# A routed two-layer feed-forward behind a linear-memory attention on one core: where the tile table is made, how the second weights reach their buffer, and how the first are copied

## The chip, the cores and the metric

The kernel runs on one core of a Trainium2 chip, as one program. The metric is the device time of an execution in microseconds. The profile and the trace come from one further, profiled execution. TensorE (PE in the rows; PEld its weight loads), VectorE (DVE), ScalarE (ACT), GpSimd (POOL) and SyncE (SP) each work off their own list of instructions and wait for each other through semaphores. SP and ACT issue plain DMA transfers, POOL the indirect ones.

## The reference, cut to what matters

```python
mod = (silu(c) @ wmod).reshape(32, 6, 1, 128)          # sa, ca, ga, sb, cb, gb
h = layernorm(x) * (1 + ca) + sa                       # x: 32 x 256 x 128
x = x + ga * attention(h)                              # a scan over 256 steps, memory 32 x 32
h = layernorm(x) * (1 + cb) + sb
# ffn: 8 experts, each token takes its best 2
probs = softmax(h @ Wg + bg); w, idx = top_k(probs, 2); w = w / sum(w)
y_e = gelu(h @ W1[e] + b1[e]) @ W2[e] + b2[e]          # 128 -> 512 -> 128, float32
x = x + gb * sum(w_e * y_e for e in idx)
```

The 8192 tokens make 16,384 rows of (token, expert). The kernel computes only the two chosen experts of a token.

## The kernel before

Everything is laid out in 64 chunks of 128 tokens, four chunks to a group, so 16 groups (`NG`), and there are three stages.

**Attention and routing.** A loop `for w in range(NG + 2)` on each engine. In iteration w TensorE makes the attention of group w and the router's logits of group l = w - 2 (`transposes2`, L1061, into bank 5; `values_logits`, L1076; `ranks`, L1137). DVE adds the attention's result to x (`gated`, `added`, L784 to L793), picks the two experts (`best_two`, L716), counts the rows per expert (`counted`, L738), places each row (`ranked`, `placed`, L769 to L782), and scales and shifts the second normalization's output in two passes (L757 and L767), which releases `h2_ready` for the next iteration's transposes. POOL sends every placed row to the array `routed` with indirect DMAs, eight per group (L414), so that each expert's rows lie together.

**Table.** When all 16 groups are counted, TensorE sums the counts over partitions (L1187), and DVE computes in some twenty small instructions (L918 to L943), each behind the one before it, which tile of 256 rows comes from where: the tiles are sorted by the group after which they are complete, so that early tiles can start while POOL still sends rows. Two small matmuls turn the table into a row (L1191), and DVE copies it for the engines to read (`tile_exp`, `tile_row`, L945 and L946). There are at most 71 tiles (`NTILE`).

**Tiles.** A software pipeline of one step per tile. Step n: SP loads tile n into one of eight places (`load_tile`, L353), after the transposes of tile n - 8 and after the output of tile n - 8 has left (`tile_out`, L365). TensorE transposes tile n (L1203), does the first layer of tile n - 1 (L1215 to L1217), the second of tile n - 2 (L1228 with the high part of the activations, L1232 with the low part), and transposes the output of tile n - 3 (L1241). Float32 accuracy comes from splitting every operand in a rounded high part and a remainder, so each product is three matmuls. ACT does the gelus of n - 1 (L595), their rounded copy `gh` (L600), the bias of n - 2 (L606) and the copy of the output of n - 3 to `ysb` (L613). DVE makes for tile n the rounded rows `th` and their rest `tl` (L974, L981), copies the expert's first weights, both halves in one cast of 1024 elements per partition, into one of two buffers (`W1s`, L977), the biases (L984), then the second weights of tile n - 1 (`W2s`, L960) and the rest `gl` of the gelus of n - 2 (L967). POOL scatters each output with two indirect DMAs to `y_rows` (L423), reading the destinations from the tile's own place in `tin`, and does this for tile 0 only when it has sent all rows of the routing. The outputs have four buffers (`YSLOTS`).

**Output.** SP loads the two outputs of each token back in 16 transfers of 512 KB into eight buffers, ACT and DVE weight and add them, POOL adds x, SP stores.

## Time and profile before

| | us |
|---|---|
| three timed runs | 493.69, 493.72, 496.19 |
| median | 493.72 |
| the profiled execution | 493.94 |
| its span, first to last instruction | 491.4 |
| TensorE busy in the span | 409.8 (83%) |
| DVE busy | 415.2 (84%) |
| ACT busy | 398.1 (81%) |
| POOL busy | 308.4 (63%) |

The span is what the trace covers; the execution's own time has 2.5 us more around it. The first 166 us or so are attention and routing, the tiles run from 196 to 444 us, the output stage from 451 us to the end. A busy share is an average over the three.

### The profile page before, as it was taken

What the parts mean: (1) busy time and instruction counts of PE and PEld (TensorE: products, weight loads), DVE (VectorE), ACT (ScalarE), POOL (GpSimd) and SP (SyncE); (2) the same over time, 40 slices, a digit from 0 to 9 for tenths busy, and PEclk for the clock granted to TensorE, in tenths of its full rate; (3) what the DMA queues carried; (4) which work ended last, traced back from release to release, by engine and by line L of the source; (5) the groups of instructions that cost most, each with busy time, mean ns of one, the idle gap of its engine ahead of it and who ended that gap; (6) DMA issues with size and microseconds to landing.
All of it is one profiled execution on the core that took longest, in us unless ns stands there. A gap on an engine that the chain in (4) does not pass through costs nothing.

```text
span 491.4 us, 11345 instructions
## 1 busy us (share of the span) xinstructions
PE 409.8 (83%) x3143; PEld 363.2 (74%) x3143; DVE 415.2 (84%) x1347; ACT 398.1 (81%) x959; POOL 308.4 (63%) x295
## 2 busy tenths in 40 slices
PE   8998999999999732996999999999999999991000
PEld 3566767777776621986999999999999999980000
DVE  4889999999998755793999999999999999970795
ACT  4598899899997531893999999999999999990861
POOL 0004777777777777887655565565566558885474
PEclk9999999999999955897999999999999999996555
DMA  4995211111111113314422223322322322201999
GB/s 126 265 238 139 68 50 52 52 51 51 51 53 49 57 55 102 93 40 116 129 84 86 84 76 83 89 73 83 88 78 80 86 83 72 70 12 44 405 342 243
DMA packets 56172, 50.34 MB, mean 102 GB/s; under 512 B 8441, under 2 KB 45733, under 8 KB 56112
## 3 DMA queue, kind: packets, MB, share of 16 engines
q1 hardware_dynamic: 46704, 32.22, 23.6%
q0 software_dynamic: 8640, 17.06, 10.4%
q8 instruction: 25, 0.41, 0.4%
q10 hardware_dynamic: 768, 0.36, 0.3%
q14 instruction: 35, 0.29, 0.2%
HBM read 27.16 MB, written 23.37 MB: 103 GB/s over the span
## 4 chain that ended last, share of the span: by engine, by line
PE 58%; ACT 17%; issue 9%; DVE 7%; DMA 5%; POOL 1%; SPq 1%; POOLq 0%; DVEq 0%; ACTq 0%
PE bank L1228 9%; ACT stage L595 8%; PE bank L1232 4%; PE kv L1089 4%; PE bank L1133 3%; DMA rows<-y_rows 3%; PE bank L1113 3%; PE bank L1073 3%; PE bank L1124 2%; PE kv L1215 2%; PE bank L1215 2%; PE bank L1217 2%; ACT att L606 2%; PE bank L1216 2%; PE kv L1217 2%
## 5 line engine op out<-in xcount | busy, mean ns | idle before, releaser
L423 POOL DMA_INDIRECT y_rows<-hn,arena x142 | 150.5, 1060 | 82.4 <-ACT hn L613 57.0
L414 POOL DMA_INDIRECT routed<-rows,pos x128 | 136.5, 1067 | 79.2 <-DVE pos L781 40.5
L967 DVE TENSOR_TENSOR gl<-stage,gh 128x1024 fp32r<-128x1024 f32 x71 | 86.5, 1218 | 4.3 <-ACT gh L600 4.3
L1228 PE MATMUL bank<-gh,W2s 128*128 128x256 f32 x568 | 80.5, 284 | 1.2 <-ACT hn L613 1.2
L600 ACT ACTIVATE gh<-stage 128x1024 fp32r<-128x1024 f32 x71 | 75.3, 1061 | 2.3
L1228 PEld LDWEIGHTS bank<-gh,W2s 128*128 128x128 f32 x568 | 73.9, 190 | 1.4 <-issue 1.4
L595 ACT ACTIVATE stage<-kv,bs 128x256 f32<-128x256 f32 x144 | 56.6, 474 | 9.8 <-PE kv L1217 9.3
L960 DVE CAST W2s<-W2hl 128x1024 fp32r x71 | 49.2, 693 | 13.6 <-PE bank L1232 4.7
L595 ACT ACTIVATE stage<-bank,bs 128x256 f32<-128x256 f32 x140 | 55.0, 475 | 6.0 <-PE bank L1217 5.3
L977 DVE CAST W1s<-W1hl 128x1024 fp32r x71 | 48.6, 685 | 0.9 <-issue 0.9
L1232 PE MATMUL bank<-gl,W2s 128*128 128x256 f32 x284 | 46.0, 284 | 0.0
L1215 PE MATMUL kv<-th,W1s 128*128 128x256 f32 x144 | 44.3, 308 | 1.8 <-DVE bs L984 1.8
L1215 PE MATMUL bank<-th,W1s 128*128 128x256 f32 x140 | 43.6, 311 | 0.0
L1217 PE MATMUL kv<-th,W1s 128*128 128x256 f32 x144 | 41.2, 286 | 0.0
L1216 PE MATMUL kv<-tl,W1s 128*128 128x256 f32 x144 | 40.9, 284 | 0.0
L1217 PE MATMUL bank<-th,W1s 128*128 128x256 f32 x140 | 40.4, 288 | 0.0
L1216 PE MATMUL bank<-tl,W1s 128*128 128x256 f32 x140 | 40.1, 286 | 0.0
L1232 PEld LDWEIGHTS bank<-gl,W2s 128*128 128x128 f32 x284 | 39.3, 190 | 0.1
L1203 PE MATMUL bank<-square,arena 128*128 128x128 f32 x142 | 28.2, 282 | 9.6 <-DMA arena<-routed 9.6
L974 DVE CAST th<-bank 128x256 fp32r<-128x256 f32 x71 | 29.6, 417 | 7.6 <-PE bank L1203 7.6
L606 ACT ACTIVATE att<-bank,bs 128x256 f32<-128x256 f32 x71 | 32.4, 457 | 2.5 <-PE bank L1232 2.5
L457 ACT ACTIVATE rows<-X,rs 128x128 f32<-128x128 f32 x64 | 26.3, 482 | 8.8 <-DVE rs L704 8.8
(187 smaller groups left out, 1026.7 us busy)
## 6 DMA issues: line engine op xcount, KB each, us to landing
arena<-routed SPq DMA_DIRECT2D x71, 132.0 KB
X<-in_L_attn_x SPq DMA_DIRECT2D x64, 64.0 KB, 2.4
rows<-y_rows SPq DMA_DIRECT2D x8, 512.0 KB, 7.3
stage<-y_rows SPq DMA_DIRECT2D x8, 512.0 KB, 6.7
out<-X SPq DMA_DIRECT2D x12, 256.0 KB, 6.2
y_rows<-hn,arena POOLq DMA_INDIRECT x142
W1hl<-in_L_ffn_W SPq DMA_DIRECT2D x2, 1024.0 KB, 6.7
routed<-rows,pos POOLq DMA_INDIRECT x128, 2.4
```

What stands on the lines that cost most here:

```text
L414: pool.indirect_dma_start(routed, bass.IndirectOffsetOnAxis(pos[:, n % RB, k * BC + j:k * BC + j + 1], 0), rows[:, n % RB, k, j, :], None) ...
L423: pool.indirect_dma_start(y_rows, bass.IndirectOffsetOnAxis(tin[:, j.place, h, D:D + 1].bitcast(I32), 0), ysb[:, j.place % YSLOTS, h, :], ...
L595: act.activation(g[:, b, f * TR:(f + 1) * TR], bank[2 + 2 * b + f // 2][:, f % 2 * TR:(f % 2 + 1) * TR], ACT.Gelu, bias=bs[:, j.place % 4, ...
L600: act.activation(gh[:, b, :], g[:, b, :], ACT.Copy).then_inc(S["gh_ready"], 1)
L960: dve.tensor_copy(W2s[:, b], W2hl[:, bass.ds(expert.pop(j.n) * FB, FB), :]).then_inc(S["w2_copied"], 1)
L967: dve.tensor_tensor(gl[:, b, :], g[:, b, :], gh[:, b, :].bitcast(F32), ALU.subtract).then_inc(S["gl_ready"], 1)
L977: dve.tensor_copy(W1s[:, b].rearrange("p h f -> p (h f)"), W1hl[:, bass.ds(e, 1)].rearrange("p a h f -> p (a h f)")).then_inc(S["w1_copied ...
L1215: pe.matmul(hid, w1h, th[:, b, :], start=True, stop=False)
L1216: pe.matmul(hid, w1h, tl[:, b, :], start=False, stop=False)
L1217: pe.matmul(hid, w1l, th[:, b, :], start=False, stop=True).then_inc(S["mm1"], 1)
L1228: pe.matmul(y, W2s[:, b, f, i * D:(i + 1) * D], gh[:, b, f * TR:(f + 1) * TR], start=(f == 0 and i == 0), stop=False)
L1232: ins = pe.matmul(y, W2s[:, b, f, 0:D], gl[:, b, f * TR:(f + 1) * TR], start=False, stop=(f == FB - 1))
```

## The change

In words: the table is made twice. The early one, after 14 of the 16 groups (`KNOWN`), knows the first 49 tiles (`KNOWN_TILES`); DVE makes it in iteration 15, ahead of the two passes over group 14's rows. Tile 0 is handled within iteration 16, and the routing of the last group stands between the first tile steps. The late table, of all groups, is made in pieces in front of and within DVE's tile work in steps 5 to 11. The second weights no longer pass through DVE: SP issues a DMA from `W2hl` to a ring of three `W2s` buffers, ahead of each tile load. The outputs have a ring of twelve buffers, and DVE copies each tile's destinations to a ring `idx` of 24, so that a place in `tin` is free once DVE and TensorE have read it. The first weights are copied half by a cast, half by a maximum over an axis of length one. The pads are placed 16 tiles later, the exponent of the pair weights moves behind the tiles, the output stage has seven input buffers, and POOL's loop over the outputs is written out. The diff, cut to its core (banks and buffers that only change place are left out):

```diff
-YSLOTS = 4
+YSLOTS = 12
+IDX = 2 * YSLOTS
+W2RING = 3
+W2LAG = 3
 NH = NCH // BC
-YB = 8
+YB = 7
...
+KNOWN = NG - 2
+KNOWN_TILES = 2 * KNOWN * BC * P // TR - (NE - 1)
...
-        W2s = sb("W2s", [P, 2, FB, 2 * D], F32R)
+        W2s = sb("W2s", [P, W2RING, FB, 2 * D], F32R)
...
+        ysb = [part[:, a, 2 * i:2 * i + 2, :] for part in (hn, vS, memory) for a in range(2) for i in range(BC // 2)]
+        idx = sb("idx", [P, IDX, 2], I32)
...
+        def row_of(n):
+            return (tile_row if n < KNOWN_TILES else late_row)[0:1, n:n + 1]
+
+        def expert_of(n):
+            return (tile_exp if n < KNOWN_TILES else late_exp)[0:1, n:n + 1]
+
+        def h2T_of(l):
+            return h2T if l < KNOWN else keys[:, l % 2, :]
+
+        def h2T_bank(l):
+            return bank[5] if l < NG - 1 else bank[6]
+
+        def router_bank(l):
+            return bank[6] if l < NG - 1 else bank[7]
+
+        def counts(late):
+            return bank[1][:, 2 * P:2 * P + NG * NE] if late else bank[5][:, 0:KNOWN * NE]
+
+        def table_columns(late):
+            return bank[1][0:1, 2 * P:4 * P] if late else bank[5][0:1, P:3 * P]
+
+        def y_out(engine, n):
+
+            if n >= 0:
+                engine.wait_ge(tile_out[n % YSLOTS], 32 * (n // YSLOTS + 1))
...
+                if j.n == KNOWN_TILES:
+                    sp.wait_ge(S["table_ready"], 4)
+                if 3 * SLOTS <= j.n < 3 * SLOTS + NE:
+                    put_pads(sp, (j.n - 3 * SLOTS,))
                 if j.n == whole_after(NG - 1):
                     sp.wait_ge(S["pads_in"], 16 * (NE + 1))
                 at_least(sp, S["th_ps"], j.n - SLOTS + 1)
+                at_least(sp, S["idx_ready"], j.n - SLOTS + 1)
                 settle(sp)
-
-                at_least(sp, tile_out[j.place % YSLOTS], y_left(j, SLOTS))
+                row = sp.value_load(row_of(j.n), min_val=0, max_val=PAD_ROW)
+                sp.dma_start(tin[:, j.place], tile_rows(row)).then_inc(tile_in[j.place], 16)
+
+            def copy_w2(j):
+
+                b = j.n % W2RING
+                at_least(sp, S["y_ps"], j.n - W2RING + 1)
                 settle(sp)
-                row = sp.value_load(tile_row[0:1, j.n:j.n + 1], min_val=0, max_val=PAD_ROW)
-                sp.dma_start(tin[:, j.place], tile_rows(row)).then_inc(tile_in[j.place], 16)
-            straight(NTILE, SLOTS, load_tile)
+                e = sp.value_load(expert_of(j.n), min_val=0, max_val=NE - 1)
+                sp.dma_start(W2s[:, b].bitcast(F32).rearrange("p f d -> p (f d)"),
+                             W2hl[:, bass.ds(e * FB, FB), :].bitcast(F32).rearrange("p f d -> p (f d)")).then_inc(
+                                 S[f"w2_copied{b}"], 16)
+
+            def feed(n):
+                j = n.back(W2LAG)
+                if j.exists(NTILE):
+                    copy_w2(j)
+                if n.exists(NTILE):
+                    load_tile(n)
+            sp.wait_ge(S["split_lo"], 2 * NE)
+            straight(NTILE + W2LAG, SLOTS, feed)
...
-                settle(pool)
+                pool.wait_ge(S["idx_ready"], j.n + 1)
                 for h in range(2):
                     pool.indirect_dma_start(
-                        y_rows, bass.IndirectOffsetOnAxis(tin[:, j.place, h, D:D + 1].bitcast(I32), 0),
-                        ysb[:, j.place % YSLOTS, h, :], None, bounds_check=2 * NTOK - 1, oob_is_err=False).then_inc(
-                            tile_out[j.place % YSLOTS], 16)
-            run_steps(pool, NTILE, SLOTS, put_y)
+                        y_rows, bass.IndirectOffsetOnAxis(idx[:, j.n % IDX, h:h + 1], 0),
+                        ysb[j.n % YSLOTS][:, h, :], None, bounds_check=2 * NTOK - 1, oob_is_err=False).then_inc(
+                            tile_out[j.n % YSLOTS], 16)
+            straight(NTILE, SLOTS, put_y)
...
-            for w in range(1, NG + 2):
+            for w in range(1, NG + 1):
...
+            act.preload_act_table_set("gelu_and_others")
...
-                    at_least(act, tile_out[j.place % YSLOTS], y_left(j, YSLOTS))
-                    act.activation(ysb[:, j.place % YSLOTS], bank[6 + b][:, TR:2 * TR].rearrange(
+                    y_out(act, j.n - YSLOTS)
+                    act.activation(ysb[j.n % YSLOTS], bank[6 + b][:, TR:2 * TR].rearrange(
                         "p (h d) -> p h d", h=2), ACT.Copy).then_inc(S["y_ready"], 1)
+            def routed_beside(n):
+                if n.n == 2:
+                    transposed2(NG - 1)
+                    second_rows(NG - 1)
+                tile(n)
+
             act.wait_ge(S["split_lo"], 2 * NE)
-            straight(NTILE + 3, SLOTS, tile)
-
+            straight(NTILE + 3, SLOTS, routed_beside)
...
+            def table_counts(late):
+
+                groups, counted_groups = shape(late)
+                cnt = counts(late).rearrange("p (g e) -> p g e", e=NE)
+                dve.wait_ge(S["cnt_ps"], 2 if late else 1)
+                k = mark(dve.tensor_copy(whole_i[:, 0:counted_groups, :], cnt))
+                if late:
+                    mark(dve.tensor_scalar(whole_i[:, NG, :], cnt[:, NG - 1, :], float(TR - 1), None, ALU.add))
+                    dve.wait_ge(S["zeroed"], 3)
+                    dve.tensor_tensor(padpos[:], cnt[:, NG - 1, :], expert_base, ALU.add).then_inc(S["pads_ready"], 1)
+                    k = mark(dve.tensor_tensor(pairw[:, 0, :], top[:, :, 1], top[:, :, 0], ALU.subtract))
+                return k
...
+            def late_reads(n):
+
+                if n == 5:
+                    late_count[0] = table_counts(True)
+                if n == 11:
+                    table_rows(True)
+
+            def late_table(n):
+
+                if n == 6:
+                    table_wholes(True, late_count[0])
+                if n == 7:
+                    table_places(True)
+                if n == 8:
+                    table_sums(True)
+                if n == 9:
+                    table_slots()
...
+            def tile(n):
+                j = n.back(2)
+                b = j.place % 2
+                if j.exists(NTILE):
+                    dve.wait_ge(S["gh_ready"], j.n + 1)
+                    at_least(dve, S["y_ps"], j.n - 1)
+                    dve.tensor_tensor(gl[:, b, :], g[:, b, :], gh[:, b, :].bitcast(F32),
+                                      ALU.subtract).then_inc(S["gl_ready"], 1)
+                j, b = n, n.place % 2
+                if j.exists(NTILE):
+
+                    dve.wait_ge(S["th_ps"], j.n + 1)
+                    if j.n == 5:
+                        dve.wait_ge(S["cnt_ps"], 2)
+                    if j.n == 11:
+                        dve.wait_ge(S["tab_ps"], 2)
+                    at_least(dve, S["mm1"], FB * (j.n - 1))
+                    dve.tensor_copy(th[:, b, :], bank[b][:, 0:TR]).then_inc(S["th_ready"], 1)
+                    e = dve.value_load(expert_of(j.n), min_val=0, max_val=NE - 1)
+                    dve.tensor_copy(W1s[:, b, 0], W1hl[:, bass.ds(e, 1), 0].rearrange("p a f -> p (a f)")).then_inc(
+                        S["w1_copied"], 1)
+                    dve.tensor_reduce(W1s[:, b, 1], W1hl[:, bass.ds(e, 1), 1].rearrange("p a f -> p f a"), AX_X,
+                                      ALU.max).then_inc(S["w1_copied"], 1)
+                    dve.wait_ge(S["th_ready"], j.n * 2 + 1)
+                    late_reads(j.n)
+                    dve.tensor_tensor(tl[:, b, :], bank[b][:, 0:TR], th[:, b, :].bitcast(F32),
+                                      ALU.subtract).then_inc(S["th_ready"], 1)
+                    at_least(dve, S["yT_ready"], j.n - 3)
+                    dve.tensor_copy(bs[:, j.place % 4, :],
+                                    bT[:, bass.ds(e, 1), :].rearrange("p a f -> p (a f)")).then_inc(
+                                        S["w1_copied"], 1)
+                    y_out(dve, j.n - IDX)
+                    dve.tensor_copy(idx[:, j.n % IDX, :], tin[:, j.place, :, D:D + 1].bitcast(I32).rearrange(
+                        "p h a -> p (h a)")).then_inc(S["idx_ready"], 1)
+            for w in range(1, NG + 1):
                 f, m, l = w + LEAD, w - 1, w - 2
...
+                if w == NG - 1:
+                    k = table_counts(False)
+                    table_wholes(False, k)
+                    table_places(False)
+                    table_sums(False)
+                    table_slots()
+                    table_rows(False)
+                if w == NG:
+                    dve.wait_ge(S["split_lo"], 2 * NE)
+                    dve.wait_ge(S["table_ready"], 2)
+                    tile(Step(0, 0, SLOTS))
...
+            def route_last():
+                l = NG - 1
+                kl = best_two(l)
+                kl = one_hot(l, kl)
+                taken(l, kl)
+                counted(l)
+                placed(l, ranked(l))
+
+            def routed_beside(n):
+                if n.n == 0:
+                    return
+                if n.n == 3:
+                    route_last()
+                late_table(n.n)
+                if n.n == KNOWN_TILES:
+                    dve.wait_ge(S["table_ready"], 4)
+                tile(n)
+            straight(NTILE + 2, SLOTS, routed_beside)
...
+                if n == KNOWN:
+                    pe.wait_ge(S["table_ready"], 2)
+                if n == NG - 1:
+                    pe.wait_ge(S["pos_ready"], n)
...
+                    if j.n == 5:
+                        pe.wait_ge(S["cum_ready"], NG)
+                        pe.matmul(counts(True), ones[:], T[:, 1:, BC, :], start=True, stop=True).then_inc(
+                            S["cnt_ps"], 1)
+                    if j.n == 11:
+                        tabled(True)
...
+                if j.n == 0:
+                    pe.wait_ge(S["h2T_ready"], NG)
+                if j.n == 1:
+                    ranks(NG - 1)
+                    pe.wait_ge(S["pos_ready"], NG)
...
+                    pe.wait_ge(S[f"w2_copied{j.n % W2RING}"], 16 * (j.n // W2RING + 1))
+                    w2 = W2s[:, j.n % W2RING]
...
+                if w == NG:
+                    pe.wait_ge(S["split_lo"], 2 * NE)
+                    tile(Step(0, 0, SLOTS))
...
+                if l == KNOWN - 1:
+                    pe.wait_ge(S["cum_ready"], KNOWN)
+                    pe.wait_ge(S["h2T_ready"], KNOWN)
+                    pe.matmul(counts(False), ones[:], T[:, 1:KNOWN + 1, BC, :], start=True, stop=True).then_inc(
+                        S["cnt_ps"], 1)
...
+                if w == NG - 1:
+                    tabled(False)
+
+            def routed_beside(n):
+                if n.n == 0:
+                    return
+                tile(n)
+                if n.n == 1:
+                    transposes2(NG - 1)
+                if n.n == 2:
+                    values_logits(NG + 1, NG - 1)
+            straight(NTILE + 3, SLOTS, routed_beside)
 
```

`table_wholes`, `table_places`, `table_sums` and `table_slots` hold the old table's instructions, for 112 columns in the early table and 136 in the late one; `tabled` is the two matmuls of L1191.

## Rows read from the trace of the kernel before

**Rows 1.** Busy time by stretch: us, busy us by engine, granted clock, DMA share, GB/s.

```profile
185.00:200.00 15.00, 6.13 (x27) 5.05 (x28) 8.41 (x30) 3.74 (x8) 11.57 (x11) 0.50 0.46 119
300.00:440.00 140.00, 140.00 (x1182) 139.66 (x1181) 132.41 (x251) 137.70 (x296) 90.45 (x85) 1.00 0.27 75
```

**Rows 2.** Chain of waits, 300 to 310 us: start us, us, what.

```profile
302.58 0.96 PE bank L1228 x8
303.54 0.48 PE bank L1232 x4
...
304.46 0.12 PE kv L1215
```

**Rows 3.** Timeline of DVE, one tile: start us, us, engine, line, operation.

```profile
427.62 1.22 DVE L967 TENSOR_TENSOR gl<-stage,gh 128x1024 fp32r<-128x1024 f32 x1
428.76 0.42 DVE L974 CAST th<-bank 128x256 fp32r<-128x256 f32 x1
429.09 0.68 DVE L977 CAST W1s<-W1hl 128x1024 fp32r x1
429.69 0.42 DVE L981 TENSOR_TENSOR tl<-bank,th 128x256 fp32r<-128x256 f32 x1
430.02 0.16 DVE L984 COPY bs<-bT 128x5 f32 x1
430.32 0.69 DVE L960 CAST W2s<-W2hl 128x1024 fp32r x1
```

**Rows 4.** Timeline of ACT beside it.

```profile
428.10 1.57 ACT L595 ACTIVATE stage<-bank,bs 128x256 f32<-128x256 f32 x4
429.70 1.06 ACT L600 ACTIVATE gh<-stage 128x1024 fp32r<-128x1024 f32 x1
```

**Rows 5.** Timeline of TensorE's weight loads beside it.

```profile
427.02 0.19 PEld L1215 LDWEIGHTS bank<-th,W1s 128*128 128x128 f32 x1
```

**Rows 6.** Timeline of DVE in iteration 15.

```profile
166.75 0.69 DVE L757 TENSOR_TENSOR rows<-rows,mod 128x512 f32<-128x512 f32 x1 [0.84 <-ACT rows L457]
```

**Rows 7.** Chain of waits from routing to tiles.

```profile
177.02 1.13 PE bank L1065 x4
...
181.16 0.38 DVE top L720 x4
...
183.44 0.28 DVE stage L918
...
189.16 0.49 SPq L367
...
193.45 0.42 DVE th L974
...
195.85 0.57 PE kv L1215
...
200.48 0.15 PE bank L1215
```

**Rows 8.** Timeline of TensorE at tiles 8 and 70.

```profile
225.19 0.69 PE L1203 MATMUL bank<-square,arena 128*128 128x128 f32 x2 [5.17 <-DMA arena<-routed]
...
433.52 0.38 PE L1203 MATMUL bank<-square,arena 128*128 128x128 f32 x2
```

**Rows 9.** Chain of waits behind the stall at tile 8.

```profile
228.44 1.71 PE bank L1228 x8
```

**Rows 10.** Timeline of DVE in the table.

```profile
186.73 0.43 DVE L935 TENSOR_REDUCE tab<-stage 128x2 f32<-128x272 f32 x1
```

**Rows 11.** Timeline of POOL: first output, a late one, the last.

```profile
217.78 1.75 POOL L423 DMA_INDIRECT y_rows<-hn,arena  x1 [0.30 <-ACT hn L613]
...
424.85 1.73 POOL L423 DMA_INDIRECT y_rows<-hn,arena  x1 [0.31 <-ACT hn L613]
...
449.38 0.97 POOL L423 DMA_INDIRECT y_rows<-hn,arena  x1 [0.30 <-issue]
```

**Rows 12.** Stretches of the execution, output stage.

```profile
456.00:460.00 4.00, 0.00 (x0) 0.00 (x0) 2.56 (x9) 3.87 (x13) 0.66 (x1) 0.50 1.05 405
```

More of the change, by code:

```diff
@@ L856, in _, with shape @@
             dve.tensor_copy(bT[:, :, FB], biasT[:, NE * FB:]).then_inc(S["setup_done"], 1)
-            for w in range(1, NG + 2):
+            def shape(late):
+                return (NG + 1, NG) if late else (KNOWN, KNOWN)
+            def table_counts(late):
[9 more added lines that the diff above has]
+                return k
@@ new lines, in table_wholes @@
+            def table_wholes(late, k):
+                groups, _ = shape(late)
+                n = groups * NE
+                after(k)
+                then(dve.memset(whole[:, 0, :], 0.0))
+                then(dve.tensor_scalar(whole_i[:, 0:groups, :], whole_i[:, 0:groups, :], TR.bit_length() - 1, None,
+                                       ALU.logical_shift_right))
+                then(dve.tensor_copy(whole[:, 1:groups + 1, :], whole_i[:, 0:groups, :]))
+                then(dve.tensor_tensor(jump[:, 0:n].rearrange("p (g e) -> p g e", e=NE), whole[:, 1:groups + 1, :],
+                                       whole[:, 0:groups, :], ALU.subtract))
@@ new lines, in table_places @@
+            def table_places(late):
+                groups, _ = shape(late)
+                n = groups * NE
+                then(dve.tensor_tensor_scan(upto[:, 0:n], square[:, 2 * P:2 * P + 1].broadcast_to((P, n)), jump[:, 0:n],
+                                            0.0, ALU.mult, ALU.add))
+                first = first_row[:, 0:n].rearrange("p (g e) -> p g e", e=NE)
+                mark(dve.memset(first_row[:, n:n + 1], float(PAD_ROW)))
+                then(dve.tensor_tensor(first, whole[:, 1:groups + 1, :], upto[:, 0:n].rearrange(
+                    "p (g e) -> p g e", e=NE), ALU.subtract))
+                mark(dve.tensor_scalar(beyond[:, 0, 0:n], upto[:, 0:n], tile_id[:, 0:1], None, ALU.is_le))
+                then(dve.scalar_tensor_tensor(out=first, in0=first, scalar=float(TR), in1=expert_base.rearrange(
+                    "p (a e) -> p a e", a=1).broadcast_to((P, groups, NE)), op0=ALU.mult, op1=ALU.add))
@@ new lines, in table_sums, with table_slots @@
+            def table_sums(late):
+                groups, _ = shape(late)
+                n = groups * NE
+                then(dve.tensor_tensor(jump[:, 0:n], first_row[:, 1:n + 1], first_row[:, 0:n], ALU.subtract))
+                then(dve.tensor_tensor(beyond[:, 1, 0:n], beyond[:, 0, 0:n], jump[:, 0:n], ALU.mult))
+                then(dve.tensor_reduce(tab[:], beyond[:, :, 0:n], AX_X, ALU.add))
+            def table_slots():
+                then(dve.tensor_copy(seg_i[:, 0:1], tab[:, 0:1]))
+                mark(dve.scalar_tensor_tensor(out=tab[:, 1:2], in0=tile_id[:, 0:1], scalar=float(TR), in1=tab[:, 1:2],
+                                              op0=ALU.mult, op1=ALU.add))
+                then(dve.tensor_scalar(seg_i[:, 1:2], seg_i[:, 0:1], NE - 1, None, ALU.bitwise_and))
+                then(dve.tensor_copy(tab[:, 0:1], seg_i[:, 1:2]))
+                dve.tensor_scalar(tab[:, 1:2], tab[:, 1:2], float(PAD_ROW), None, ALU.min).then_inc(S["tab_cols"], 1)
@@ L1093, in values_logits @@
                     if has(l):
-                        e = pe.matmul(lg[:, j, :], h2T[:, j * P:(j + 1) * P], WgS[:], start=False, stop=(j == BC - 1))
+                        e = pe.matmul(lg[:, j, :], h2T_of(l)[:, j * P:(j + 1) * P], WgS[:], start=False, stop=(j == BC - 1))
                         if j == BC - 1:
@@ L1151, in ranks, with tabled @@
                 pe.matmul(r, tri[:], T[:, n, 0:BC, :], start=False, stop=True).then_inc(S["rk_ps"], 1)
-            for w in range(NG + 2):
+            def tabled(late):
+                pe.wait_ge(S["tab_cols"], 2 if late else 1)
+                at = table_columns(late)
+                for i in range(2):
+                    ins = pe.matmul(at[:, i * P:i * P + NTILE], tab[:, i:i + 1], ident[:, 0:NTILE],
+                                    start=True, stop=True)
+                ins.then_inc(S["tab_ps"], 1)
@@ L1154, in _ @@
+            for w in range(NG + 1):
                 l = w - 2
@@ L1182, in _ @@
                         keep_clock(1)
-            pe.wait_ge(S["cum_ready"], NG)
-            pe.wait_ge(S["o_read"], NG)
-            pe.matmul(bank[7][:, 0:NG * NE], ones[:], T[:, 1:, BC, :], start=True, stop=True).then_inc(
-                S["cnt_ps"], 1)
-            pe.wait_ge(S["tab_cols"], 1)
-            for i in range(2):
-                ins = pe.matmul(bank[0][0:1, i * P:i * P + NTILE], tab[:, i:i + 1], ident[:, 0:NTILE],
-                                start=True, stop=True)
-            ins.then_inc(S["tab_ps"], 1)
```

216 lines of the change are left out of this document (75 added, 141 removed).

## The prediction

> **What bounds the kernel now.** I read the busy table by stretch first, then the chain of waits, then the timelines of the engines, then POOL, then the DMA share.
>
> From 300 to 440 us TensorE is busy in all of the 140 us [rows 1]. The chain of waits lies on it there: a matmul of 256 columns every 0.12 us, twelve of them for the first layer, eight in 0.96 and four in 0.48 us for the second, and 0.44 us for the four transposes [rows 2]. That is 12 x 0.12 + 0.96 + 0.48 + 0.44 = 3.32 us per tile (3.31 by the start times), and 71 tiles need 235 us whatever feeds them. ACT is 98% busy beside it, DVE 95%.
>
> TensorE falls short in two places. From 185 to 200 us it works 6 of 15 us at a granted clock of 0.50, the lower level of 1.2 GHz [rows 1]: the chain goes from the last group's routing (181.16) over the table's 18 small DVE instructions (183.44) to SP, which loads tile 0 (189.16), to DVE's first copy (193.45) and the first real matmul at 195.85 [rows 7]. And for 5.17 us it waits for tile 8, until 225.19 [rows 8]: SP may not refill a place before the output of the tile before it has left, and POOL, still scattering rows of the routing, starts the first output at 217.78 [rows 11]. Then the matmuls run at the low level once more (eight in 1.71 for 0.96 us [rows 9]). From the first matmul (tile 0's, 195.85) to tile 69's, 0.44 behind 433.52 [rows 8], lie 238.1 us; 69 x 3.31 are 228.6. So 9.5 us are lost inside the tile stage.
>
> **The change part by part.**
>
> *Early table.* The table of the first 49 tiles needs the counts of 14 groups; DVE now makes it in iteration 15, behind the last state step, where it was idle for 0.84 us up to 166.75 [rows 6], so from 165.9. The old table took 189.16 - 183.44 = 5.7 us from first instruction to SP's turn [rows 7]; with 112 columns for 136 on ten instructions and two instructions moved away I take 5.2: ready at 171.1. It stands ahead of the two passes over group 14's rows (0.69 us each, 1.5 with the hops, from 166.75 on before), so these end at 172.6 rather than 168.2: the edit first costs 4.4 us on the routing chain. Group 14's transposes and logits take 4.1 us at the low clock (177.02 to 181.16, group 15's before [rows 7]): 176.7. Its routing 2.3 (181.16 to 183.44): 179.1. Tile 0's data, from SP's turn to DVE's copy 4.3 us (189.16 to 193.45), are there by 175.4. DVE's work on tile 0 took 2.4 us (193.45 to 195.85): first matmul at 181.5, **14.3 us earlier**.
>
> *Last group's routing among the first tiles.* Before it lay ahead of 195.85, now in tile steps 1 to 4. Step 1: twelve matmuls at 0.21 (1.71/8 [rows 9]) to 184.1, then group 15's transposes to 185.3 (its passes end at 183.1). Step 2: the clock rose 4.6 us after the first matmul before (200.48, the first short pitch [rows 7]); so 0.44 + 1.7 + 1.44 us, then 2.2 of logits, to 191.1. Step 3: TensorE waits for the ranks and positions (2.3 us beside its own 1.7, 193.8 in all) and for DVE, which makes gl only behind the routing: 195.7. Step 4 waits for DVE's tile work: 199.7. From 181.1 four steps would have ended at 194.4: **5.3 us lost again**. With a clock that stays low through step 4 it would be 4 more.
>
> *Late table in steps 5 to 11.* Some 25 small DVE instructions, with their hops the 5.7 us of the old chain and 0.5 of the moved ones. They stand in front of tile work that, below, has no slack but DVE's own 0.3 to 0.4 us per step: 6.2 - 7 x 0.37 = **3.6 us**. It is nothing if TensorE doesn't wait, 6.2 if DVE has no idle time.
>
> *Ring of twelve outputs, own ring of indices.* SP no longer waits for outputs, ACT first meets the ring at tile 12, near 237 by this sum, when POOL, which scatters rows until about 217 as before, has long sent outputs 0 to 2 (1.27 us each, from 0.97 and 0.30 idle [rows 11]). So the 5.17 us and the slow step behind them (3.31 x 1.71/0.96 = 5.9 us) go: 5.2 + 2.6 = 7.8 us. What is late next is nothing: tile n is loaded when tile n-6 is done, three steps ahead.
>
> *Second weights by DMA.* DVE loses a cast of 0.69 us a tile [rows 3]. The transfer is 512 KB inside SBUF, which no row shows. Nearest: the loads of y at 405 GB/s with the engines full [rows 12], 1.3 us, a share of 0.39 of a step beside the 0.27 of now [rows 1]. The lower bound is that price, the upper one twice that (each byte read and written in SBUF): 2.6 us, with 0.9 for the rest more than a step. I take the first. SP issues it when tile j-3 is done, TensorE wants it 2 x 3.31 + 1.9 = 8.5 us later; issue, flight and 1.3 us are under 5. Every tile load now stands behind it in SP's queue: 1 to 1.5 us later, with 9.9 us of room. The Trainium skill (SBUF — State Buffer, "Summary: rules for kernel authors") would price it at 436 GB/s, 1.2 us; the sum would be the same.
>
> *First weights, half cast, half maximum.* The cast of 1024 elements lasts 0.68, and the next starts 0.60 behind it: 1024/1.92 ns and 0.07. A cast of 512 is then 0.33. For the maximum of 512 the nearest row is the reduction of 272 elements in 0.43 us, about one element per 1/0.96 ns and 0.15 [rows 10], so a pitch of 0.60; one extra cycle for each one-element row can't be excluded (that row has two long rows), then 1.13. Together 0.93 for 0.60. On DVE's busy time this is harmless: 1.14 + 0.33 + 0.93 + 0.33 + 0.15 + 0.1 (index copy) = 3.0 of 3.31. But it lies in a loop over two tiles. From TensorE's weight load at 427.02 [rows 5] to the gelu at 428.10: 1.08; gelus 1.60, gh 1.06 (429.70) [rows 4]; gl 1.14, th 0.33, first weights 0.93, tl 0.33, bias 0.16 [rows 3], two hops 0.10: 6.73 us, where two steps are 6.62. Now it has slack: 6.40 by these rows, of which the cast at 430.32, ahead of gl, takes 0.14. So a step becomes 3.36, **+0.05 x 66 = 3.3 us**. Bounds: nothing, and with the slow maximum (7.26/2 = 3.63) +0.32 a tile.
>
> The Trainium skill (VectorE: DVE Perf Modes, "Rules for kernel authors") speaks against this edit: `tensor_reduce` on a hot path runs at one element per cycle and is the slowest DVE operation. The trace agrees with the rate ([rows 10], 0.43 us). By it the maximum is 0.6 and not the 0.27 of a cast, which is the 3.3 us above.
>
> *POOL.* Its scatters take 0.97 us, but 1.73 where a DVE cast falls on their end (424.85) [rows 11], so that at the end POOL runs a scatter behind: the last starts at 449.38, 4.9 us after the last output. With half the casts gone the last three tiles' six scatters follow their outputs: last start 447.7, **1.65 us earlier**. The Trainium skill (SBUF — State Buffer, "SBUF: two separate sides") has the same as a rule: a DVE copy in a two-port mode locks GpSimd out of writing descriptors. By it alone, without the maximum, the gain would be half of that.
>
> *Rest.* Two table loads of ACT go, one comes; the exponent of the pair weights moves behind the tiles, under POOL's drain and ACT's wait for y: nothing. Seven y buffers for eight: seven loads of 1.3 us keep the DMA engines full for 9 us, and the eighth follows the first weighting, which comes once the first load has landed: nothing, at most 1 us. In the output stage nothing else changes.
>
> **Sum.** Profiled execution before 493.94 (span 491.4 and 2.5 around it; 0.2 over the median of 493.72). -14.3 + 5.3 + 3.6 - 9.5 (all that the tile stage lost before: the stall, 7.8, and 1.7 at its start, which the 5.3 count anew) + 3.3 - 1.65 = -13.3. The same by the start of tile 70's step: 199.7 + 3.6 + 65 x 3.36 = 421.7 for 433.5, and -1.65: -13.5. I forecast **480.5 us**.
>
> **Rivals.**
> (a) The maximum at two cycles an element: the loop over two tiles sets the step at 3.63. For: no row has one-element rows, L935's has two. Against: that row fits one cycle [rows 10]. +0.27 x 66 over the forecast = 17.8: **498 us, slower than before**. It decides from a maximum of about 0.95 us pitch on, where the gain is eaten. Chance 0.06.
> (b) The SBUF transfer at half rate: 2.6 + 0.9 = 3.5 us of DMA per step, second weights late from the third ring turn on; for: nothing but the missing row; against: 405 GB/s with reading and writing. +0.15 to 0.2 x 66: **491 us**. Chance 0.05.
> (c) The loop has no excess (a hop less, or the gelu waited for ACT itself): the step stays 3.31, and the late table finds slack: 480.5 - 3.3 - 1 = **476 us**. Chance 0.27.
> (d) The handover is worse (low clock to step 5, late table at full price): 4 + 2.6: **486 us**. Chance 0.17.
> (e) The early table doesn't help because routed rows or the pads hold the tiles: at 181 POOL has 37 us of rows before it, 29 scatters or under four of the 16 groups, and tile 41 is the first to want the thirteenth. Excluded.
> The forecast has 0.45.
>
> **Numbers.** Range 475 to 489: (a) and (b) stay outside. Faster by over 0.5% (what a measurement can tell from none): all but (a) and half of (b), 0.92; same 0.03; slower 0.05.
>
> **What would show it.** First matmul of a tile near 181.5 and no gap over 1 us from tile 5 on; the two passes over group 14 near 171 to 172.6; steps 1 to 4 taking 18 us; steps of 3.31 or 3.36; a maximum of some 0.68 us; DMA share 0.65; POOL's last start within 3.3 us of the last output. Wrong if TensorE waits for second weights, if the maximum takes over 0.9, or if the step is over 3.4.

## The result and the profile after

The changed kernel takes **489.18 us** (median of 4 runs, 488.44 to 489.97); the kernel before took 494.76 beside it. The ratio is 0.9886, 95% interval 0.9862 to 0.991: faster by 1.1%, or 5.6 us, where 480.5 us, 13.3 less, was forecast and 475 to 489 given as range. Its profiled execution took 489.49 us (span 486.8, mean granted clock 0.932), before 493.94 (491.4, 0.916).

Busy time by stretch in the changed kernel, columns as in [rows 1]; the second line is all of the steady tile stage:

```profile
185.00:200.00 15.00, 13.69 (x115) 12.96 (x114) 11.81 (x39) 12.61 (x27) 11.65 (x12) 1.00 0.43 143
300.00:434.00 134.00, 131.75 (x1092) 130.16 (x1092) 113.70 (x267) 127.37 (x273) 109.60 (x81) 1.00 0.66 226
```

TensorE works 13.7 of the 15 us where it worked 6.1, at the clock's upper level. In the steady stage it's still busy 98% of the time, DVE has fallen from 95% to 85%, the DMA share has risen from 0.27 to 0.66, and POOL has risen from 65% (90.45 of 140) to 82% (109.60 of 134), though it sends the same two scatters a tile. That last number points at where the gain goes. The page's line on the new transfer (out<-in, queue, operation, count, KB each, median us from issue to landing):

```profile
W2s<-W2hl SPq DMA_DIRECT2D x71, 512.0 KB, 3.3
```

The chain of waits from routing to tiles (start us, us, what), the answer to [rows 7]:

```profile
171.33 0.61 DVE rows L808
...
172.71 1.13 PE bank L1201 x4
...
176.85 0.38 DVE top L771 x4
...
181.79 0.56 PE kv L1324
...
203.02 0.31 DVE stage L935
```

The first real matmul starts at 181.79 and not at 195.85; the late table (L935) now comes at 203, among the tiles. TensorE's timeline at tile 5, at three waits in the middle and at tile 70, the answer to [rows 8]:

```profile
198.36 0.38 PE L1306 MATMUL bank<-square,arena 128*128 128x128 f32 x2
...
283.11 0.44 PE L1306 MATMUL bank<-square,arena 128*128 128x128 f32 x2 [0.46 <-DMA arena<-routed]
...
290.87 0.44 PE L1306 MATMUL bank<-square,arena 128*128 128x128 f32 x2 [0.47 <-DMA arena<-routed]
...
300.70 1.22 PE L1343 MATMUL bank<-gh,W2s 128*128 128x256 f32 x8 [1.11 <-DMA W2s<-W2hl]
...
423.46 0.38 PE L1306 MATMUL bank<-square,arena 128*128 128x128 f32 x2
```

Tile 70 starts at 423.46 for 433.52: TensorE is 10.1 us earlier at the end of its stage. The profiled execution as a whole is only 4.5 us shorter. The rest goes between ACT and POOL. ACT's copy of the last output, and POOL's scatters (first, three in mid-stage, last), the answer to [rows 11]:

```profile
434.22 0.38 ACT L656 ACTIVATE memory<-bank 128x256 f32<-128x256 f32 x1 [0.25 <-PE bank L1356]
```

```profile
216.49 0.99 POOL L470 DMA_INDIRECT y_rows<-hn,idx  x1 [0.30 <-issue]
...
353.69 1.81 POOL L470 DMA_INDIRECT y_rows<-vS,idx  x1 [0.30 <-issue]
355.81 0.97 POOL L470 DMA_INDIRECT y_rows<-vS,idx  x1 [0.30 <-issue]
357.09 1.75 POOL L470 DMA_INDIRECT y_rows<-vS,idx  x1 [0.30 <-issue]
...
444.64 0.97 POOL L470 DMA_INDIRECT y_rows<-memory,idx  x1 [0.30 <-issue]
```

The last output is ready at 434.61 and POOL's last scatter starts at 444.64, 10.0 us later (4.9 before). From 216.49 on each scatter is marked 0.30 behind the one before: POOL is never short of work. From the seventh tile to the last few, one of the two of nearly every tile takes some 1.8 us for 0.97. DVE's timeline beside it says what lies there:

```profile
353.43 1.23 DVE L1002 TENSOR_TENSOR gl<-stage,gh 128x1024 fp32r<-128x1024 f32 x1 [0.43 <-issue]
354.57 0.42 DVE L1013 CAST th<-bank 128x256 fp32r<-128x256 f32 x1
354.91 0.42 DVE L1015 CAST W1s<-W1hl 128x512 fp32r x1
355.24 0.68 DVE L1017 TENSOR_REDUCE W1s<-W1hl 128x512 fp32r x1
```

The long scatter starts 0.26 us into gl, the subtraction that reads two operands of SBUF, and ends at 355.50; the short one (355.81) has gl behind it. Over the stage 61 scatters start between 0.13 and 0.88 us into gl, and each of them ends 2.07 or 2.08 us behind gl's start: the length is 1.95 us at 0.13 in, 1.81 at 0.26, 1.54 at 0.53, 1.19 at 0.88. All others take 0.97 to 1.00, the two that start 0.02 and 0.03 us into gl included. And 1.80 + 0.30 + 0.97 + 0.30 = 3.37 us is the step of a tile. POOL sends one tile per step, always at the same place beside gl, so it keeps whatever backlog it has. In the kernel before, gl is just as long, but POOL, with no backlog, starts when ACT has copied:

```profile
342.51 0.99 POOL L423 DMA_INDIRECT y_rows<-hn,arena  x1 [1.05 <-ACT hn L613]
343.81 0.98 POOL L423 DMA_INDIRECT y_rows<-hn,arena  x1 [0.30 <-issue]
```

```profile
341.23 1.22 DVE L967 TENSOR_TENSOR gl<-stage,gh 128x1024 fp32r<-128x1024 f32 x1
```

That is 1.28 us behind gl's start, just clear of it, with over a microsecond idle each step.

The same hold is in the kernel before as well, late in the stage. At 403.4 POOL stands still once for 2.15 us (why is open), which puts it a scatter behind, and it stays a scatter behind:

```profile
405.55 1.15 POOL L423 DMA_INDIRECT y_rows<-hn,arena  x1 [2.15 <-ACT hn L613]
407.00 0.97 POOL L423 DMA_INDIRECT y_rows<-hn,arena  x1 [0.30 <-issue]
408.28 1.73 POOL L423 DMA_INDIRECT y_rows<-hn,arena  x1 [0.30 <-ACT hn L613]
```

From there on the second scatter of most tiles starts 0.54 us into gl and takes 1.73, and 0.97 + 0.30 + 1.73 + 0.31 = 3.31 us is that kernel's step. The scatter at 424.85 in [rows 11] is one of these.

I call *lag* the time from the end of ACT's copy of an output to the start of its scatter. From the traces, in us:

| kernel | tile 0 | 10 | 20 | 35 | 60 | tile 70's step starts | last output copied (start) | last scatter starts |
|---|---|---|---|---|---|---|---|---|
| before | 10.0 | 0.8 | 0.8 | 0.8 | 2.1 | 433.52 | 444.08 | 449.38 |
| changed | 21.5 | 13.1 | 13.1 | 8.5 | 8.5 | 423.46 | 434.22 | 444.64 |

POOL's routing scatters end at nearly the same time as before (216.2 for 217.5), the tiles start 14 us earlier: so the lag starts higher. POOL works off 8 us of it up to tile 7, while the steps are long (3.4 to 4.5 us) and few scatters fall into gl, and then no more for as long as the steps are regular. Of the fall from 13.1 to 8.5 some 3 us are TensorE losing time at tiles 28 to 34, and 1.5 are POOL's: while TensorE stumbles, scatters fall clear of gl, and POOL sends nine tiles (22 to 30) in 28.8 us where nine steps are 30.3.

### The profile page after: what moved, and what is told of

Same layout as the page of the kernel before. It is cut to its first block, busy times and chain, and to the rows that moved or that the text cites. A ratio compares the mean times of both kernels' runs of the same rounds, so it can differ in the third digit from the quotient of the medians.

```text
span 486.8 us, 11741 instructions
## 1 busy us (share of the span) xinstructions
PE 410.3 (84%) x3148; PEld 360.3 (74%) x3148; DVE 404.7 (83%) x1439; ACT 398.2 (82%) x958; POOL 342.8 (70%) x295
## 4 chain that ended last, share of the span: by engine, by line
PE 36%; issue 22%; POOL 13%; DVE 12%; SPq 5%; ACT 5%; DMA 3%; DVEq 1%; POOLq 1%; ACTq 0%
POOL y_rows L470 13%; PE kv L1227 4%; DVE bank L1130 3%; PE bank L1251 3%; PE bank L1271 3%; PE bank L1209 3%; PE bank L1262 2%; PE bank L1343 2%; PE bank L1244 2%; PE bank L1188 2%; PE bank L1232 2%; PE bank L1183 2%; ACT arena L511 2%; SPq L396 1%; PE bank L1347 1%
## 5 line engine op out<-in xcount | busy, mean ns | idle before, releaser
L1002 DVE TENSOR_TENSOR gl<-stage,gh 128x1024 fp32r<-128x1024 f32 x71 | 87.2, 1228 | 31.0 <-ACT gh L643 30.3
L1343 PEld LDWEIGHTS bank<-gh,W2s 128*128 128x128 f32 x568 | 72.9, 188 | 4.2 <-DMA W2s<-W2hl 1.7
L470 POOL DMA_INDIRECT y_rows<-vS,idx x48 | 63.5, 1322 | 14.6 <-issue 14.6
L470 POOL DMA_INDIRECT y_rows<-hn,idx x48 | 62.3, 1297 | 14.6 <-issue 14.0
L470 POOL DMA_INDIRECT y_rows<-memory,idx x46 | 60.4, 1313 | 14.0 <-issue 13.7
L1017 DVE TENSOR_REDUCE W1s<-W1hl 128x512 fp32r x71 | 48.1, 678 | 0.0
L1324 PE MATMUL bank<-th,W1s 128*128 128x256 f32 x140 | 42.9, 306 | 1.3 <-DVE bs L1024 1.2
L1326 PE MATMUL bank<-th,W1s 128*128 128x256 f32 x140 | 39.5, 282 | 0.0
L1324 PEld LDWEIGHTS kv<-th,W1s 128*128 128x128 f32 x144 | 27.6, 191 | 5.7 <-DVE bs L1024 4.4
```

Of the source, the lines that this page charges most:

```text
L470: pool.indirect_dma_start(y_rows, bass.IndirectOffsetOnAxis(idx[:, j.n % IDX, h:h + 1], 0), ysb[j.n % YSLOTS][:, h, :], None, bounds_check ...
L1002: dve.tensor_tensor(gl[:, b, :], g[:, b, :], gh[:, b, :].bitcast(F32), ALU.subtract).then_inc(S["gl_ready"], 1)
L1017: dve.tensor_reduce(W1s[:, b, 1], W1hl[:, bass.ds(e, 1), 1].rearrange("p a f -> p f a"), AX_X, ALU.max).then_inc(S["w1_copied"], 1)
L1324: pe.matmul(hid, w1h, th[:, b, :], start=True, stop=False)
L1326: pe.matmul(hid, w1l, th[:, b, :], start=False, stop=True).then_inc(S["mm1"], 1)
L1343: pe.matmul(y, w2[:, f, i * D:(i + 1) * D], gh[:, b, f * TR:(f + 1) * TR], start=(f == 0 and i == 0), stop=False)
```

## Experiments

All medians stand beside runs of the kernel before on the same chip (494.3 to 495.3 us); in brackets stand the ratio to them and its 95% interval. "The changed kernel" is the base unless the edit says otherwise.

**1. gl without a second SBUF operand.** In place of the subtraction stands a maximum over one operand; gl is then g itself, so the kernel leaves out the subtraction of gh.

```diff
-dve.tensor_tensor(gl[:, b, :], g[:, b, :], gh[:, b, :].bitcast(F32), ALU.subtract)
+dve.tensor_reduce(gl[:, b, :], g[:, b, :].rearrange("p (f a) -> p f a", a=1), AX_X, ALU.max)
```

> Leaves out a part: gl is a one-input maximum over an axis of length one (gl = g), not g - gh, so the output is off; its length should be the same 1.22 us. Theory 1 (an indirect DMA that POOL starts while DVE subtracts two SBUF inputs, gl, waits for its end: in the changed kernel its duration is 2.02 us less its start behind gl's, which keeps POOL at one tile a step and its lag at 8.5 us): all scatters take 0.97 us, POOL catches up 0.8 us a tile, the last starts within 3.3 us of the last output, about 482 to 483 us. Rival 2 (the casts of the weights hold POOL, as I predicted): scatters as before, 489. Rival 3 (the fuller DMA engines make the scatters slow): 489.

Measured: **483.18 us** (0.9793, 0.9739 to 0.9846), step 3.362. The instruction on DVE is as long as before, 1.22 us:

```profile
233.34 1.22 DVE L1002 TENSOR_REDUCE gl<-stage 128x1024 fp32r<-128x1024 f32 x1 [0.44 <-ACT gh L643]
```

POOL's timeline beside it, where it still has a backlog and starts inside gl:

```profile
233.53 0.97 POOL L470 DMA_INDIRECT y_rows<-vS,idx  x1 [0.30 <-issue]
```

This scatter starts 0.19 us into gl; in the changed kernel one that started there took 1.88. Of the 13 that start inside gl twelve take 0.97 and one 1.02; five others are longer, 1.22 at most. The lag goes 18.6, 6.0 (tile 10), 2.1 (15), 0.8 from tile 20. The last output's copy starts at 433.92, the last scatter at 438.26. TensorE's part is unchanged (tile 70 at 423.16), so the 6 us are POOL's alone. DVE being busy isn't what holds a scatter. Whether it is the operation or its second operand, this run can't say; experiment 5 does.

**2. Pads spread out.** From tile 24 to 47 every third tile puts one expert's pad rows, instead of eight tiles in a row.

```diff
-if 3 * SLOTS <= j.n < 3 * SLOTS + NE:
-    put_pads(sp, (j.n - 3 * SLOTS,))
+if 3 * SLOTS <= j.n < 3 * SLOTS + 3 * NE and j.n % 3 == 0:
+    put_pads(sp, (j.n // 3 - SLOTS,))
```

> The eight pads are placed at every third tile from 24 on rather than at eight tiles in a row. Theory (SP needs 4.1 us for a step with three DMAs and 2.9 with two; it falls behind in those eight steps and TensorE stalls at tiles 29 to 35 for 3.2 us): the stalls go, tile 70 starts 3.2 us earlier. Theory 1 adds: POOL no longer gains on TensorE in the stalls, its lag stays 13.1 us for 8.5, so the time stays near 489 (-1 to +1). Rival: the stall is on the path that ends last, 486.

Measured: **491.26 us** (0.9939, 0.9918 to 0.9959). The waits at tiles 28 to 34 are gone and tile 70 starts at 420.72, 2.7 us earlier. The lag stays at 13.1 and the last scatter starts at 445.72, 1.1 later. So the pads were the cause of those waits, and taking them away brings nothing while POOL is held. SP's own timeline in the changed kernel shows why they cost:

```profile
281.27 0.63 SPq L405 DMA_DIRECT2D W2s<-W2hl  x1
282.71 0.40 SPq L300 DMA_DIRECT2D routed<-padrow  x1
284.24 0.38 SPq L397 DMA_DIRECT2D arena<-routed  x1
285.40 0.50 SPq L405 DMA_DIRECT2D W2s<-W2hl  x1
...
289.60 0.50 SPq L405 DMA_DIRECT2D W2s<-W2hl  x1
290.93 0.39 SPq L397 DMA_DIRECT2D arena<-routed  x1
292.62 0.50 SPq L405 DMA_DIRECT2D W2s<-W2hl  x1
```

With three DMAs a step SP needs 4.1 us (281.27 to 285.40), with two 3.0 (289.60 to 292.62). Eight steps at 4.1 would put it some 6 us behind (an estimate: 8 x (4.1 - 3.36)); the tiles' data and the second weights come late.

**3. First weights in one cast.**

```diff
-dve.tensor_copy(W1s[:, b, 0], ...)       # half the columns
-dve.tensor_reduce(W1s[:, b, 1], ..., AX_X, ALU.max)
+dve.tensor_copy(W1s[:, b].rearrange("p h f -> p (h f)"), W1hl[:, bass.ds(e, 1)].rearrange("p a h f -> p (a h f)"))
```

> Both halves of the first weights in one cast of 1024 elements, as in the kernel before. The loop over two tiles (0.33 us longer by the maximum) predicts a step of 3.31 rather than 3.36, so -3.3 us for the last tile's start. Theory 1 for POOL: a scatter started in gl now also meets the longer cast, so POOL settles at 0.53 us behind gl's start with 1.73 us, still one tile a step, the lag unchanged: 486. Rival (the maximum keeps POOL free, a cast holds it more): lag grows, 489 to 493. Rival (the loop isn't what sets 3.36): step 3.36, 489.

Measured: **492.46 us** (0.9952, 0.993 to 0.9973). The step is 3.312: rival (c)'s length, which confirms that the loop over two tiles held it at 3.36. Tile 70 starts at 419.50, 4 us earlier, and the kernel is 3 us slower: POOL's routing scatters are held too and its first output starts at 220.55 for 216.49, the lag is 21.9 at tile 10 and 16.5 at tile 60, the last scatter starts at 446.79. POOL's and DVE's timelines:

```profile
354.43 1.68 POOL L470 DMA_INDIRECT y_rows<-vS,idx  x1 [0.30 <-issue]
356.42 0.97 POOL L470 DMA_INDIRECT y_rows<-vS,idx  x1 [0.30 <-issue]
```

```profile
353.83 1.23 DVE L1002 TENSOR_TENSOR gl<-stage,gh 128x1024 fp32r<-128x1024 f32 x1 [0.62 <-ACT gh L643]
```

Here the scatter starts 0.6 into gl and still takes 1.68, more than 2.07 less 0.6. With the full cast behind gl the held scatters end 2.28 us behind gl's start (most of them 2.27 in the kernel before, which has the same cast there), 0.2 later than in the changed kernel. So the full cast adds to the hold.

**4. Second weights cast by DVE again,** into the ring of three, with the first weights in one cast: the change without its transfers and its maximum.

```diff
-copy_w2(j)                               # SP
+dve.tensor_copy(W2s[:, j.n % W2RING], W2hl[:, bass.ds(expert.pop(j.n) * FB, FB), :])
```

> The second weights are cast by DVE again (into the ring of three) and the first in one cast, so DVE works as in the kernel before, but with early table, ring of twelve outputs and index copy; SP issues no weight transfers. DVE has 3.1 us of work for a step of 3.31: step 3.31, no stall at tiles 29 to 35 (SP has two DMAs a step there). POOL by theory 1: one tile a step, lag about 13 us: 485 to 487. If the weight transfer is worth something to the tile stage: step over 3.33, 489 or more. If the lag comes from full DMA engines: lag under 4 us, 478.

Measured: **494.11 us** (0.999, 0.9969 to 1.0012). That is 7 us above the 485 to 487 expected. Step 3.312 and no wait at tiles 28 to 34, as expected, but both scatters are held (1.50 and 1.21 us), the lag stands at 18.5 from tile 10 on. Early table and ring with DVE's work as before bring nothing: tile 70 starts 13.9 us earlier than in the kernel before (419.62), and all of it ends in POOL's backlog.

**5. The gelus in PSUM.** ACT writes the gelu in place in its PSUM banks; gh and gl read it there, so gl has one operand of PSUM and one of SBUF.

```diff
-g = stage[:, 0:HALF].rearrange("p (b f) -> p b f", b=2)
+g = [part[:].rearrange("p a f -> p (a f)") for part in (kv, hid45)]
-at_least(pe, S["gelu"], FB * (j.n - 1))
+at_least(pe, S["gl_ready"], j.n - 1)
```

> The gelus stay in PSUM (ACT writes them over the first layer's sums, in place); gh and gl are made from there, so gl has one input from SBUF and one from PSUM; everything is computed. Theory 1 (it is gl's second SBUF input that holds POOL's scatters, as its removal in e1 freed them): scatters of 0.97 us beside gl, the lag falls to 0.8 us by tile 20, last scatter 4 us after the last output, 482 to 484 us as e1. Rival (any DVE instruction of that length would hold them unless it is a reduction): lag stays at 8.5 us or more, 489. ACT reads PSUM for gh: 1.0 us or a little less.

Measured: **481.54 us** (0.973, 0.9692 to 0.9768; its profiled execution took 486.37 and started the tiles 2.8 us later). DVE's timeline and POOL's, again where POOL still has a backlog:

```profile
236.38 1.22 DVE L1004 TENSOR_TENSOR gl<-kv,gh 128x1024 fp32r<-128x1024 f32 x1 [0.38 <-ACT gh L645]
```

```profile
236.63 0.97 POOL L472 DMA_INDIRECT y_rows<-memory,idx  x1 [0.30 <-issue]
```

The operation and its length are those of the changed kernel, only one operand lies elsewhere, and a scatter that starts 0.25 us into it takes 0.97 for 1.82. The 15 scatters that start inside gl take 0.97 to 1.02; six others are longer, 1.22 at most. The lag is 5.0 at tile 10 and 0.8 from tile 20. So it is the second SBUF operand that holds POOL. The step is 3.335 for 3.364, as gh, too, is shorter from PSUM (1.03 us for 1.06); by tile 70's start that is worth some 0.8 us of the 7.6.

**6. Ring of four outputs.** `YSLOTS = 4`, `IDX = 24` for 12 and 24.

> The changed kernel with four output buffers instead of twelve (the index ring stays at 24). ACT can't write output 4 (due near 211) before output 0 has left; POOL starts it at 216.5 as before and it lands near 221: a stall of about 10 us in the tile stage, once; while it lasts POOL works off its lag, which then can't exceed four tiles. Last output at 444 rather than 434, lag at the end 0.8 to 4 us instead of 8.5: 491 to 494 us. If the ring were worth nothing: 489; if its whole stall counted: 499.

Measured: **493.64 us** (0.9979, 0.9959 to 0.9999). TensorE's timeline:

```profile
220.58 1.83 PE L1343 MATMUL bank<-gh,W2s 128*128 128x256 f32 x7 [8.40 <-ACT hn L656]
```

TensorE waits 8.4 us for ACT, ACT for a free output, and the step takes 14.1 us, with a granted clock of 0.61 from 216 to 220 and 0.53 from 220 to 224, the lower level for most of that time. Then the lag is 3.0, 0.8 by tile 30, and 1.8 at tile 60. So the ring of twelve does what it should (TensorE doesn't wait), and the stall it removes is also what let POOL catch up: twelve instead of four are worth 4.5 us (493.64 to 489.18), of some 9 us that TensorE gains by it (tile 70 at 423.46 for 432.09).

**7, 8. Everything together.** Edits 5 and 2, then 5, 2 and 3.

> As e6, with the pads at every third tile (e2's edit, which alone gained nothing because POOL's lag took it back). With the lag gone the stall of some 3 us is on the path: 3 us less than e6, 479 to 481. Rival (the pads never mattered): as e6.

> As e8, and both halves of the first weights in one cast. e3 showed a step of 3.31 for 3.36, taken back by POOL, whose lag grew from 8.5 to 16.5 us. With gl no longer holding POOL the cast alone leaves it 3.31 - 2.54 = 0.8 us of slack a step less up to 0.6 of blocking, so it still catches up by tile 50: 476 to 478 us. Rival (a cast holds POOL as gl did): lag of 10 us or more at the end, 483 or more.

Measured: **479.93 us** (0.9689, 0.9653 to 0.9725) and **476.04 us** (0.9611, 0.9576 to 0.9647). In the last one no step is over 3.32 us from tile 12 on, the usual one is 3.312, tile 70 starts at 415.43, the lag is 9.9 at tile 10 and 0.8 from tile 25, and the last scatter starts at 430.19, 4.0 behind the last output.

Spreading the pads lost 2.1 us alone (489.18 to 491.26) and brings 1.6 here (481.54 to 479.93). The intervals of these last two overlap, so the 1.6 isn't clear of the noise; in the traces tile 70 starts 246.0 us behind tile 0 in experiment 5 and 243.1 with the pads spread. The single cast lost 3.3 alone and brings 3.9.

**9. The same without the transfers:** gelus in PSUM, both weights cast by DVE.

> e9's gelus in PSUM and one cast for the first weights, but the second weights cast by DVE as in the kernel before, and the pads in eight tiles in a row (SP has no weight transfers to issue). Two casts a step, 1.2 us, stand in POOL's way. Theory: the step stays 3.31, POOL catches up more slowly (lag 0.8 us by tile 40 at the latest, or some us at the end if the casts hold it more), late table steps longer, as DVE has 0.2 us of idle time for 0.9: 478 to 481 us. If the transfers inside SBUF brought nothing: 476 as e9. If DVE needs them gone for the step: step over 3.33.

Measured: **490.43 us** (0.9916, 0.9887 to 0.9945). That is 9 us above the 478 to 481 expected. POOL's timeline, then DVE's:

```profile
353.44 1.49 POOL L469 DMA_INDIRECT y_rows<-vS,idx  x1 [0.30 <-issue]
355.24 1.22 POOL L469 DMA_INDIRECT y_rows<-vS,idx  x1 [0.30 <-issue]
```

```profile
353.41 0.69 DVE L1001 CAST W2s<-W2hl 128x1024 fp32r x1
...
355.65 0.68 DVE L1022 CAST W1s<-W1hl 128x1024 fp32r x1
```

1.49 + 0.30 + 1.22 + 0.30 = 3.31, once more exactly the step: two casts of 1024 hold POOL as well as gl did, and the lag stands at 13.7 (11.9 at the end). With one cast a step (experiment 8) POOL works its backlog off. So the transfers are worth 14.4 us (490.43 to 476.04; this kernel also has the pads in a row, which SP, with two DMAs in each of those steps, has room for). Of these 4.5 are TensorE's (tile 70 at 419.90 and 415.43), the rest is POOL's.

**10. Edit 5 in the kernel before.**

> The kernel before with the gelus in PSUM alone. There POOL's lag is 0.8 us for most of the tile stage whatever gl does, since ACT waits for it at the fifth tile; the step is TensorE's 3.31. Theory 1 gives only the scatters of the routing beside the first tiles (some 0.8 us each, four of them, which end the wait for tile 8) and the end (lag 0.8 for 2.1 us): -2 to -5 us, 490 to 493. Rival (the gain of e6 is not POOL's but ACT's or DVE's, from PSUM): -10 as between e6 and the changed kernel, 485.

Measured: **490.72 us** (0.9914, 0.9884 to 0.9944), the step that ends at tile 8's start 6.3 for 8.65 us, tile 70 at 430.60, last scatter 445.5. By itself it gains about three quarters of what the whole change does (0.9914 and 0.9886; the intervals overlap).

## Why the forecast was wrong

Point by point, on the profiled executions (480.6 by the sum, 489.49 measured, 8.9 more):

- *Early table*: right. First matmul 181.79 for 181.5. *Last group's routing*: tile 5 at 198.36 for 199.7, so 1.3 better. *Late table*: steps 5 to 11 exceed 3.36 by 3.4 us for 3.6. *Loop over two tiles*: step 3.364 for 3.36, by the maximum of 0.68 us; experiment 3 confirms the cause (3.312 without). *Ring*: no wait at tile 8. *Transfer*: 512 KB land in 3.3 us at the median, DMA share 0.66 for 0.65. *Rest*: from the last scatter's start to the end of the span 42.2 us, before 42.0.
- **Step that was missed: SP with three DMAs.** Of the ring it was said that "what is late next is nothing", and of the second weights that "every tile load now stands behind it in SP's queue: 1 to 1.5 us later, with 9.9 us of room". That holds for two DMAs a step. The change also puts the pads into tiles 24 to 31, where SP takes 4.1 us a step for 3.36; the sum counted the pads nowhere. Cost 3.2 us in TensorE's timeline (experiment 2 removes it). With it tile 70 starts at 423.46 for 421.7.
- **Step that failed: *POOL*.** It put the long scatters down to "1.73 where a DVE cast falls on their end", looked at the last three tiles alone, and took the last start 3.3 us behind the last output. Measured 10.0: **6.8 us**, three quarters of the error. Two things were wrong. The cause was misread: it is gl's second SBUF operand that holds a scatter in the changed kernel (experiments 1 and 5), with casts of 1024 adding to it (3) or doing the same two at a time (4 and 9); the scatter at 424.85 that the forecast read starts 0.54 us into gl. So halving the casts freed nothing. And the backlog was not carried along: at 181 POOL still had 37 us of rows, which rival (e) used to show that the tiles have their data; the same number says that POOL's first output starts at 216.5 whatever TensorE does, some 21 us behind. POOL can work off 3.36 - 2 x 1.27 = 0.8 us a tile if nothing holds it, and nothing at all if one scatter a tile costs 0.83 more. Even with free scatters the last one starts 4.0 us behind the last output, not 3.3 (experiments 1, 5, 7 and 8), so 0.7 of the 6.8 is a mis-sized end and 6.1 the hold.

1.8 (tile 70's start) + 0.2 (from it to the last output) + 6.8 + 0.2 = 9.0 us, the 8.9 within the reading. One product of the forecast is off by as little: 69 x 3.31 is 228.4 and not 228.6, so the tile stage lost 9.7 us and not 9.5.

The Trainium skill (SBUF — State Buffer, "SBUF: two separate sides") names both kinds: a VectorE operation in a two-port mode, or one with two SBUF inputs against a GpSimd operation that reads SBUF, shares a port pair with GpSimd as an exclusive lock, and the later one blocks. The forecast used its first half only. The traces agree with both: two SBUF inputs 1.81 us, one SBUF and one PSUM input 0.97, a reduction as long 0.97, two casts of 1024 from SBUF up to 1.49. Where the Trainium skill goes on, in the same section, to report that a `tensor_tensor` was not seen to stall a DMA, the traces differ: gl is one, and 61 scatters of the changed kernel waited for it.

None of the rivals was it. (a) to (d) all asked when TensorE is late; the kernel's end is set by POOL from the first output on. The short step of rival (c) alone wouldn't have helped: experiment 3 has it, by the single cast, and is slower.

Three things stay open. Experiment 2 came out 2.1 us slower than the changed kernel, of which its trace shows 1.1 in the last scatter's start: without the stalls POOL has no chance to catch up by 1.5. The rest lies behind the last scatter, where the traces take 41.9 to 44.0 us to the end of the span (44.0 in experiment 2, 42.2 in the changed kernel) for reasons that no run here shows. How a cast of 1024 behind gl makes a held scatter 0.2 us longer wasn't measured apart. And what stopped POOL for 2.15 us in the kernel before isn't known.

## What to carry to other kernels

When a producer is moved ahead, carry the consumer's backlog through to the end: what it has left when the stage begins, and how much it can work off per step with its durations as they are *beside its neighbours*, not alone. A queue that runs back to back beside a periodic blocker can lock to its period and keep its lag to the end of the stage; then every gain upstream is given back, single fixes look worthless or harmful (experiments 2 and 3), and the same fixes pay once the lock is gone (7 and 8). Look for VectorE instructions with two SBUF operands, or large SBUF casts, beside GpSimd's indirect DMAs first: moving one operand to PSUM cost nothing here and was worth 7.6 us.

## What the runs showed of the hardware

- An indirect DMA of 128 rows takes POOL 0.97 us. Started 0.13 to 0.88 us into a 1.22 us subtraction of two SBUF operands it ends 2.07 us after that one's start (61 scatters), so it takes up to 1.95; with a cast of 1024 elements behind the subtraction 2.28 us. Inside a maximum of the same length with one operand, or the subtraction with one operand in PSUM, it takes 0.97 to 1.02.
- Two casts of 128x1024 a step make the scatters 1.22 and 1.49.
- A maximum over rows of one element, 128x512, takes 0.68 us and the next instruction starts 0.60 behind it; a cast of the same size takes 0.42 and 0.33.
- SP needs 1.2 to 1.7 us for each DMA of these loops (start to start, register loads and waits with it), so two per step of 3.3 us fit (3.0) and three don't (4.1).
- 512 KB copied inside SBUF each step (DMA share 0.66 for 0.27) left the step of the tiles as it was: 3.312 us with the copies and one cast (experiments 3 and 8), 3.312 without them (4).
